# The higher-expert addition of each tile issued one tile later in place of two, and two empty additions left out

### Which function is being tuned?

```python
_, selected = jax.lax.top_k(scores + expert_bias[None, :], K)          # K = 2 of E = 16
top_scores = jnp.take_along_axis(scores, selected, axis=1)
top_scores = top_scores / (top_scores.sum(-1, keepdims=True) + 1e-20)
...
for e in range(E):
    gu = x @ experts_gate_up[e]
    g, u = jnp.split(gu, 2, axis=-1)
    routed = routed + comb[:, e:e + 1] * (jax.nn.silu(g) * u @ experts_down[e])
return (shared + routed).reshape(b, s, h)
```

### What does the change do?

The higher addition of tile n - 1 now stands before the lower addition of tile n in GpSimd's queue; before it was that of tile n - 2. The higher addition of tile 0 and the lower one of tile 46 are left out: no row of expert 0 is anyone's higher expert, and none of expert 15 anyone's lower. The higher addition of tile n now waits for the lower one of tile n - 1 in place of that of tile n: the lower expert of a token has its tiles ahead of those of the higher one. The other semaphore counts follow. ScalarE's wait before it reuses a buffer of `y` still asks for both additions of tile n - 6.

```diff
+            def add_low(n):
+
+                pool.wait_ge(s["yc"], n + 1)
+                if n >= 2:
+                    pool.wait_ge(s[f"low{n % 2}"], 16 * (n // 2))
+                add_rows(n, 0, s[f"low{n % 2}"])
+
             def add_high(n):
 
-                pool.wait_ge(s[f"low{n % 2}"], 16 * (n // 2 + 1))
-                if n >= 2:
-                    pool.wait_ge(s[f"high{n % 2}"], 16 * (n // 2))
+                if n == TILES - 1:
+                    pool.wait_ge(s["yc"], n + 1)
+                pool.wait_ge(s[f"low{(n - 1) % 2}"], 16 * ((n - 1) // 2 + 1))
+                if n >= 3:
+                    pool.wait_ge(s[f"high{n % 2}"], 16 * ((n - 1) // 2))
                 add_rows(n, 1, s[f"high{n % 2}"])
 
             for n in range(TILES):
                 if n >= 2:
-                    add_high(n - 2)
-                pool.wait_ge(s["yc"], n + 1)
-                add_rows(n, 0, s[f"low{n % 2}"])
+                    add_high(n - 1)
+                if n < TILES - 1:
+                    add_low(n)
                 if n + XG < TILES:
                     pool.wait_ge(s["share"], n + 1)
                     load_x(n + XG)
-            for n in range(TILES - 2, TILES):
-                add_high(n)
+            add_high(TILES - 1)
```

More of the change, by code:

```diff
@@ L1469, in _ @@
             ready(E - 1)
-            for p in range(2):
-                sp.wait_ge(s[f"low{p}"], 16 * ((TILES + 1 - p) // 2))
-                sp.wait_ge(s[f"high{p}"], 16 * ((TILES + 1 - p) // 2))
+            sp.wait_ge(s["low0"], 16 * (TILES // 2))
+            sp.wait_ge(s["low1"], 16 * (TILES // 2))
+            sp.wait_ge(s["high0"], 16 * (TILES // 2))
+            sp.wait_ge(s["high1"], 16 * (TILES // 2))
         @block.gpsimd
@@ L1721, in copy_y @@
                 if n >= YB:
-                    act.wait_ge(s[f"high{n % 2}"], 16 * ((n - YB) // 2 + 1))
+                    act.wait_ge(s[f"low{n % 2}"], 16 * ((n - YB) // 2 + 1))
+                if n > YB:
+                    act.wait_ge(s[f"high{n % 2}"], 16 * ((n - YB + 1) // 2))
                 nc.scalar.activation(y[:, n % YB, :], ps_y[p][:, :], ACT.Copy, scale=share[:, n:n + 1]).then_inc(s["yc"], 1)
```

### What did one profiled run look like?

One profiled execution on the slowest core, in us unless ns is written; L12 is line 12 of the kernel. 1 busy time (PEld: TensorE's weight loads), 2 busy tenths in 40 slices (PEclk: granted clock), 3 DMA queues, 4 the chain that ended last, 5 costly groups with the idle time before them and its releaser, 6 DMA issues. The chain is left out here.

```text
span 1219.5 us, 31225 instructions
## 1 busy us (share of the span) xinstructions
PE 1168.4 (96%) x13184; PEld 582.3 (48%) x13186; DVE 691.4 (57%) x1150; ACT 475.9 (39%) x669; POOL 390.2 (32%) x504
## 2 busy tenths in 40 slices
PE   6999999999999999999999999999999999999996
PEld 3444434444545544545545554544444444444442
DVE  3833595756787665668675776877557222222220
ACT  3320324533555453555453455555622222222221
POOL 5112311211320320221122131111102677767675
PEclk9999999999999999999999999999999999999998
DMA  9321885104384201364500245200145666678640
GB/s 204 103 79 32 190 160 120 29 15 119 70 160 84 73 24 29 88 121 99 118 12 16 86 95 95 73 3 3 73 143 165 159 175 138 166 200 244 164 81 3
DMA packets 119890, 122.24 MB, mean 100 GB/s; under 512 B 25760, under 2 KB 85280, under 8 KB 119632
## 3 DMA queue, kind: packets, MB, share of 16 engines
q1 hardware_dynamic: 101744, 98.59, 31.8%
q0 software_dynamic: 17296, 21.17, 9.0%
q10 hardware_dynamic: 720, 0.61, 0.2%
HBM read 94.63 MB, written 41.29 MB: 111 GB/s over the span
## 5 line engine op out<-in xcount | busy, mean ns | idle before, releaser
L683 DVE TENSOR_REDUCE mx<-ps_m 128x2 f32<-128x1024 f32 x256 | 313.0, 1223 | 193.6 <-PE ps_m L1024 189.2
L892 ACT ACTIVATE prob<-ps_s 128x1024 f32<-128x1024 f32 x256 | 262.3, 1025 | 322.6 <-PE ps_s L1024 321.7
L1024 PE MATMUL acc<-xnT,wring 128*32 128x512 f32 x1888 | 249.5, 593 | 0.6 <-DVE first_z L619 0.6
L1858 PE MATMUL ps_gu<-ring,xgT 128*128 x376 | 176.7, 593 | 1.0 <-DVE xgT L1564 1.0
L1507 POOL DMA_INDIRECT out<-y,dest x94 | 146.9, 1562 | 77.9 <-ACT y L1723 60.1
L1024 PE MATMUL ps_s<-q_stack,k_stack 99*32 99x512 bf16 x2048 | 161.9, 380 | 4.4 <-ACT prob L892 3.8
L1024 PE MATMUL ps_m<-k_stack,q_stack 96*32 96x512 bf16 x1952 | 153.5, 380 | 9.7 <-DVE mx L683 8.1
L1564 DVE COPY xgT<-ps_x 128x512 f32<-128x512 f32 x47 | 32.5, 692 | 202.1 <-PE ps_x L1828 130.1
L1209 PE MATMUL ps_o<-prob,values 128*32 128x128 f32 x4096 | 138.6, 273 | 0.0
L1209 PEld LDWEIGHTS ps_o<-prob,values 128*32 128x32 f32 x4096 | 116.5, 110 | 44.5 <-issue 38.9
L1024 PEld LDWEIGHTS ps_m<-k_stack,q_stack 96*32 96x32 bf16 x1952 | 56.0, 96 | 127.0 <-issue 72.1
(11 more groups left out here) (282 smaller groups left out, 1201.6 us busy)
## 6 DMA issues: line engine op xcount, KB each, us to landing
ring<-in_w_experts SPq DMA_DIRECT2D x96, 256.0 KB
wring<-in_w_in SPq DMA_DIRECT2D x80, 256.0 KB, 4.3
q_stack<-part_rows SPq DMA_DIRECT2D x96, 128.0 KB, 4.8
wring<-in_w_out SPq DMA_DIRECT2D x32, 256.0 KB, 2.9
part_rows<-part SPq DMA_DIRECT2D x20, 384.0 KB, 4.3
out<-x SPq DMA_DIRECT2D x4, 1024.0 KB, 4.8
xt<-in_x SPq DMA_DIRECT2D x14, 256.0 KB, 4.8
k_stack<-part_rows SPq DMA_DIRECT2D x48, 64.0 KB, 3.2
```

The costliest lines, as they stand in the source:

```text
L683: nc.vector.tensor_reduce(mx[:, n % G, 2 * u:2 * u + 2], ps_m[:, :, :], AX.X, ALU.max).then_inc(s_max, 1)
L892: nc.scalar.activation(prob[:, slot % PROB, :, :], ps_s[:, :, :], ACT.Exp, scale=SCALE).then_inc(s_exp, 1)
L1024: ins = nc.tensor.matmul(dst[c:c + 32, :], stationary[:, c:c + 32], moving, start=start, stop=stop, tile_position=(0, c))
L1858: ins = nc.tensor.matmul(ps_gu[p][:, :], xgT[:, p, k * P:(k + 1) * P], weights(own)[:, k * 2 * F:(k + 1) * 2 * F], start=(k == 0), stop=(k ...
```

### What were the times without the change?

| | |
|---|---|
| time, median of 3 runs | 1223.71 us (1220.49 to 1224.94) |
| profiled execution, its own time | 1221.35 us |
| its span | 1219.5 us |
| PE busy | 1168.4 us (96%) |
| DVE busy | 691.4 us (57%) |
| ACT busy | 475.9 us (39%) |
| POOL (GpSimd) busy | 390.2 us (32%) |
| L1507 POOL, the additions | 94 of 1562 ns, 146.9 us |
| L1496 POOL, the gathers | 47 of 1035 ns, 48.6 us |
| first and last addition start | 946.5 us and 1214.7 us |

### Faster or slower?

The edit hardly moved the run time (-0.31%).

The changed kernel takes 1219.47 us (median of 20 runs, 1216.94 to 1222.61) against 1223.72 us of the kernel before (median of 20 runs). The ratio is 0.9969, with a 95% interval of 0.9961 to 0.9977: a gain of 0.31%, or 3.8 us by the ratio.

The account below looks back on a forecast made before the run. The prediction took TensorE to bound the expert loop, leaving only the end to win: two GpSimd slots, 2 x 1.86 = 3.7 us, off 1223.7 us gave 1220.0 us, range 1216.5 to 1223.5.

Parts of the forecast that it names:

- the loop has nothing to win: Expert loop: TensorE is the bound, GpSimd's additions have slack in every tile, so no new wait and no gain there.
- two slots of 1.86 us go: End of GpSimd's queue: higher addition of 44 moves earlier, lower of 46 is gone; 2 x 1.86 = 3.7 us saved.
- the addition of tile 0 is worth nothing: Tile 0: leaving out its higher addition saves nothing, since GpSimd waits there anyway.
- an empty addition costs its making at the end and nothing in a gap: GpSimd's queue: dropping the lower of 46 saves a 1.86 us slot at the end; dropping tile 0's saves nothing.
- the landing of tile 45's lower addition is in time: Before the last addition: 2.16 us for landing, 2.17 us sufficed before; if later, up to 1 us of gain lost.
- the landing behind the last addition stays: After the last addition: its landing to the end of the span stays at 3.2 us.
- the earlier place could make GpSimd fall behind: Loop: earlier transfers delay landings beyond about 1 us slack; 45 tiles cost 0.25 us more each, 1231 us; slower chance 0.03.

### Why was the prediction right, and what it passed over?

The main cause of the measured outcome is the length of the unbroken run of indirect additions that GpSimd still has to issue once the last results come. The change cuts it from five additions to three, at 1.86 us each, and the loop ahead of it keeps its time. In the traces the last addition starts 5.78 us after ScalarE's last scaling before and 2.06 us after the change: 3.72 us. The measured ratio, 0.9969 (0.9961 to 0.9977), is 3.8 us.

- **That the loop has nothing to win** was read from TensorE's 1.0 us of idle time over 376 matmuls and from GpSimd's 60 us of waiting for ScalarE. It holds: the loop takes 280.09 us before and 280.11 us after, and ScalarE's scalings are 5.81 us apart in both.
- **That two slots of 1.86 us go** was the whole sum, 3.7 us. With the new order alone (the empty additions of tile 0 and tile 46 put back) the ratio was 0.9983 (0.9974 to 0.9992), and with these two left out alone, in the old order, 0.9985 (0.9973 to 0.9997). Both intervals stay below 1, so each part brings something; they overlap that of both parts together (0.9955 to 0.9981, measured again with one more register operation per tile on TensorE), so the size of each is read from the traces. In the traces the last addition came 1.85 and 1.86 us later than with both parts. So each part brings one slot: the order takes the higher addition of tile 44 out of the run, and the lower one of tile 46 is no longer issued. That the order brings it all, or that the empty additions do, is ruled out.
- **That the addition of tile 0 is worth nothing** holds. With both empty additions back in the new order, the tail grew by one slot and the loop by 0.02 us.
- **That an empty addition costs its making at the end and nothing in a gap** was implied. Four more of them at the end made the ratio 1.0038 against 0.9968 without them and moved the last addition by 7.43 us, that is 1.86 us each. The same four in GpSimd's gaps left it at 0.9974 (0.996 to 0.9988) and moved the last addition by 0.19 us.
- **That the landing of tile 45's lower addition is in time** (2.16 us from the end of its descriptors to the start of the last addition) holds, with little to spare and on a premise that the prediction did not state. It argued from the kernel before, where 2.17 us sufficed behind the lower addition of tile 46, which never moves a row. That carries over because the last tiles are empty on this input (nine additions from 1189.7 us on moved 0.01 MB together). Where GpSimd did wait for an empty landing, it took 1.94 us, little less than the 2.16 us; a landing of 128 rows took 3.87 us and would not have fitted. How long one of a few rows would take there, no run shows.
- **That the landing behind the last addition stays** holds within 0.12 us: from its end to the end of the span it was 3.23 us before and 3.11 us after.
- **That the earlier place could make GpSimd fall behind** (the prediction's way to a slower kernel, 1231 us) did not come true, and the reason deserves more than the half sentence the prediction gave it. The new place is free only because the change also lets the higher addition wait for the lower one of the tile before its own. With the old wait, for its own tile's lower addition, and the new place, the ratio was 1.0404 (1.0383 to 1.0425), 50 us more span than the changed kernel. There a 128-row addition landed 3.87 us after its descriptors were made, so GpSimd's cycle became 7.22 us against TensorE's 5.81 us, and it waited 80.7 us in all. The prediction's estimate for a lagging GpSimd, 0.25 us per tile, was far from what this failure costs, about 1.1 us per tile.

The Trainium skill, on the page "DMA: Bandwidth & Descriptors", section "Anatomy of one DMA — SWDGE (gpsimd) path", gives such a transfer a fixed part of about 2.0 us, mostly the receipt of the last write, and a part that grows with the bytes at 436 GB/s. By it a 262 KB addition would take an estimated 2.6 us. For the empty addition the trace agrees (1.94 us from the end of the descriptors to the next start). The full one took 3.87 us: its rows cost 1.93 us more than none, where the rate gives an estimated 0.6 us, and the measurement decides. The Trainium skill, on the page "Perfetto Trace Analysis", section "DMA Instruction — SWDGE (GPSIMD)", says that the profiled instruction ends when the descriptors are made and not when the data have moved. The trace agrees: the row lasts 1.57 us where 128 rows move and 1.55 us where none do.

### What carries over to other kernels?

Work that an engine off the critical path issues in order becomes critical after the last result; count the instructions that stand behind the last wait, and take each out by moving it into an earlier gap or by not issuing it. Judge an instruction there by its making and not by its data: here an indirect addition that moved no row cost 1.55 us of GpSimd and a full one 1.57 us. Before an instruction is moved up in a queue, look at what it waits for: if that is a transfer issued just ahead of it, the whole queue stops for the landing, so the dependency has to be loosened along with the move. And when an earlier wait is taken as proof that a landing comes in time, see whether the data behind both are the same.

### What did the runs show of the hardware?

An indirect addition with all 128 rows skipped took GpSimd 1.55 to 1.57 us plus 0.30 us to the next one, nearly the same as one with all 128 rows (1.57 us). Its landing took half as long, 1.94 against 3.87 us, and a wait of 5.82 us for a landing was seen while weights were loading.

In two of eight profiled executions (the one with the empty additions left out alone and the one with four more in the gaps) TensorE's granted clock fell to half, from 2.4 to 1.2 GHz, at the start of the expert loop, and 1.66 to 1.70 us were lost ahead of the first result. The rows by stretch are, for the changed kernel with one more register operation per tile on TensorE and then for the kernel with the empty additions left out alone: stretch, length, busy us of PE, PEld, DVE, ACT and POOL, granted clock, DMA share, GB/s.

```profile
933.00:936.00 3.00, 2.02 (x8) 1.07 (x8) 2.41 (x6) 0.00 (x0) 2.09 (x4) 1.00 0.76 220
936.00:939.00 3.00, 3.00 (x12) 1.52 (x11) 1.77 (x4) 0.33 (x1) 0.80 (x1) 1.00 0.87 272
```

```profile
933.00:936.00 3.00, 1.98 (x7) 1.22 (x8) 2.23 (x5) 0.00 (x0) 2.11 (x3) 0.93 0.72 201
936.00:939.00 3.00, 3.00 (x7) 1.43 (x7) 1.85 (x5) 0.00 (x0) 0.94 (x1) 0.50 0.84 260
939.00:942.00 3.00, 3.00 (x8) 1.28 (x7) 0.85 (x4) 0.38 (x1) 0.00 (x0) 1.00 1.08 366
```

In both kernels TensorE had just waited 0.76 us for the first gathered rows and 0.98 us for their transposed copy; the clock fell in one and not in the other, so what decides it stays open here. It is a reason to compare stretches of two traces and not only their spans: the effect sought here, 1.86 us, is hardly larger than this one.
